# Attention probabilities formed in transposed layout by a second score product, in the first of three stages

## The chip, the cores and the metric

The kernel runs on one core of one Trainium2 chip. The metric is the device time of one execution in microseconds (us). A core has TensorE (matrix products), VectorE, ScalarE and GpSimd, and SyncE, which here only issues transfers. TensorE writes to PSUM, which has 8 banks of 128 x 512 float32.

## The reference

Four layers run one after the other over a batch of 4 sequences of 512 tokens with 512 channels: a cross-attention layer, two recurrent layers, and an attention layer that pools latents. Only the first is touched:

```python
q = hidden_state @ Wq + bq            # 32 heads of 16 channels
k = encoder_hidden_state @ Wk + bk    # 8 key heads, each for 4 query heads
v = encoder_hidden_state @ Wv + bv
scores = jnp.einsum('bkgld,bksd->bkgls', q, k) * scale
scores = scores + encoder_attention_mask[:, :, None, :, :]
attn = jax.nn.softmax(scores, axis=-1)
out = jnp.einsum('bkgls,bksd->bkgld', attn, v)
out = out @ Wo + bo
x = out + hidden_state                # then a layer norm
```

## The kernel before

`layer0` does the first layer batch by batch (b = 0 to 3). Each of the functions `sp`, `pe`, `dve`, `act` and `pool` writes one engine's instructions in program order; nothing is rearranged, and the engines meet only at the semaphores in the code.

In a batch TensorE first projects keys and queries (L278) and values (L282). Queries and keys are split into three bfloat16 parts (L461 to L511) and stacked by transfers into `qs` and `ks`, 96 rows each, so that one bfloat16 product gives float32-like scores.

The attention then runs in 128 steps, one for each of 32 heads and each of `LT` = 4 blocks of 128 queries. In a step TensorE makes the score tile (L313, 128 queries x 512 keys). VectorE adds the mask, negates it and keeps the row minimum, which is minus the row maximum `nmax` (L425, recorded as CUSTOM_DVE_ANT_0 and a short reading). ScalarE takes the exponential and the row sum `den` (L482). TensorE turns four 128 x 128 blocks of the result (`turn`, L303, seven steps behind the scores), and VectorE (L402) or ScalarE (L471), in turn, copies the turned tile from PSUM to `pT`. For every four heads and each of 4 blocks of keys a mixing group (`mix`, L324) multiplies four turned tiles by the values; its four products stand in four column ranges of the array. Every eight heads the reciprocals of the row sums are spread and turned (L409, L413, L333), copied (L489) and multiplied in (L434). Score tiles go round three banks, turned tiles round three others.

After the last step come the output projection (L351), the residual (L450) and the normalisation, which VectorE does at the start of the next batch (L360 to L375), with GpSimd's addition of beta (L502). The loop `for step in range(STEPS)` is in `pe`, `dve` and `act` and sets the order on each.

## Time and profile before

| | us |
|---|---|
| median of 3 runs | 4563.69 (4563.56 to 4566.95) |
| profiled execution, its own time | 4561.62 |
| span of the profile | 4559.8 |
| TensorE, VectorE, ScalarE, GpSimd busy in the span | 3818.1, 2979.0, 1462.1, 1633.6 |

In a profile a row names the line, the engine (PE is TensorE, PEld its loading of weights, DVE VectorE, ACT ScalarE, POOL GpSimd, SP SyncE), the operation and the tiles (output, then inputs; the `l0_` names of this stage are shown as `l_`). A float32 product is recorded as two matmuls, a bfloat16 or float32r product as one. The granted clock is given as a share of TensorE's 2.4 GHz. A busy share is a mean over a stretch, and an engine that is idle while another is full costs nothing.

### The profile page before, as it was taken

To read this page: it belongs to the slowest core of one execution; us is meant where nothing else is said; L and a number is where in the kernel's file an instruction comes from. 1 tells how busy PE (TensorE), PEld (TensorE's weight loads), DVE (VectorE), ACT (ScalarE), POOL (GpSimd) and SP (SyncE) were. 2 spreads that over 40 slices of the span, in tenths; PEclk is the share of its full clock that TensorE was granted. 3 is DMA by queue.
4 is the path that set the end of the run, shared out by engine and by line. 5 is a ranking of instruction groups with operands and counts; after the bars stand their busy time and mean duration, and the time that the engine had idled before them with its cause. 6 is when DMAs were issued, how large, how long until landed. Compare 5 with 4: busy or idle time off the path is not lost. (4 is left out here: it accounts for less than half of the span.)

```text
span 4559.8 us, 45695 instructions
## 1 busy us (share of the span) xinstructions
PE 3818.1 (84%) x15488; PEld 1833.4 (40%) x15488; DVE 2979.0 (65%) x4588; ACT 1462.1 (32%) x3020; POOL 1633.6 (36%) x1455
## 2 busy tenths in 40 slices
PE   6988989578887969878796985769999999989988
PEld 3544545233333423333333332324544544544543
DVE  4776868368997878888787889714812821840660
ACT  5675858111111211111121111103711720641550
POOL 1011010257756656575655655613202202201310
PEclk9999999788888979888897986779999999999999
DMA  5042240211011110101111010123113213212311
GB/s 138 10 90 41 59 80 1 75 37 37 19 37 56 56 64 28 49 35 42 50 46 56 28 60 15 46 114 118 46 64 109 61 46 120 58 57 76 85 45 37
DMA packets 89640, 261.61 MB, mean 57 GB/s; under 512 B 14272, under 2 KB 37696, under 8 KB 72512
## 3 DMA queue, kind: packets, MB, share of 16 engines
q1 hardware_dynamic: 68960, 211.72, 14.6%
q0 software_dynamic: 18432, 37.77, 3.5%
q10 hardware_dynamic: 2016, 9.19, 0.5%
q8 instruction: 124, 2.03, 0.2%
q14 instruction: 108, 0.88, 0.1%
HBM read 208.83 MB, written 49.81 MB: 57 GB/s over the span
## 5 line engine op out<-in xcount | busy, mean ns | idle before, releaser
L1374 POOL TENSOR_TENSOR rw_S<-rw_S,rw_recept 128x512 f32<-128x512 f32 x512 | 728.9, 1431 | 601.0 <-DVE rw_S L1107 545.2
L1107 DVE TENSOR_TENSOR_SCAN rw_S<-rw_decay,rw_s,rw_kv 128x512 f32<-128x512 f32 x512 | 819.3, 1618 | 9.0
L1031 PE MATMUL psum<-rw_xf,rw_w 128*128 128x512 f32 x1280 | 598.2, 617 | 11.0 <-DVE rw_xf L1217 6.4
L482 ACT ACTIVATE l_p<-l_nz,l_nmax 128x512 f32<-128x512 f32 x512 | 365.5, 716 | 63.7 <-DVE l_nmax L425 62.4
L1859 ACT ACTIVATE l_p<-l_nz,l_nmax 128x1024 f32<-128x1024 f32 x256 | 294.4, 1150 | 262.6 <-DVE l_nmax L1779 252.8
L1031 PEld LDWEIGHTS psum<-rw_xf,rw_w 128*128 128x128 f32 x1280 | 245.2, 197 | 322.8 <-issue 309.4
L303 PE MATMUL psum<-ident,l_p 128*128 128x128 f32 x2048 | 324.5, 283 | 47.5 <-ACT l_pT L471 43.8
L1637 PE MATMUL psum<-ident,l_p 128*128 128x128 f32 x2048 | 317.7, 287 | 40.7 <-ACT l_wv L1849 16.2
L425 DVE CUSTOM_DVE_ANT_0 l_nz<-psum,l_mask 128x512 f32<-128x512 f32 x512 | 331.1, 683 | 12.5 <-PE psum L313 8.7
L1101 DVE TENSOR_TENSOR rw_kv<-psum,rw_key 128x1024 f32<-128x1024 f32 x256 | 312.2, 1220 | 29.9 <-PE psum L955 20.3
L955 PE MATMUL psum<-rw_value_parts,rw_pick 32*128 32x512 f32 x1024 | 212.0, 497 | 139.1 <-DVE rw_kv L1101 136.5
L303 PEld LDWEIGHTS psum<-ident,l_p 128*128 128x128 f32 x2048 | 244.1, 144 | 201.5 <-ACT l_pT L471 114.6
L1637 PEld LDWEIGHTS psum<-ident,l_p 128*128 128x128 f32 x2048 | 232.1, 143 | 213.2 <-DVE l_wv L1761 53.7
L1779 DVE CUSTOM_DVE_ANT_0 l_nz<-psum,l_mb 128x1024 f32<-128x1024 f32 x256 | 310.2, 1214 | 3.0 <-PE psum L1650 3.0
L1894 POOL TENSOR_TENSOR l_parts<-l_part,l_parts 128x512 fp32r<-128x512 f32 x48 | 60.8, 1267 | 682.2 <-ACT l_parts L1842 682.2
L966 PE MATMUL psum<-rw_S,rw_places 128*32 128x512 f32 x1024 | 163.9, 713 | 156.0 <-POOL rw_S L1374 156.0
L1828 DVE TENSOR_TENSOR l_att<-psum,l_att 128x512 f32<-128x512 f32 x16 | 9.9, 683 | 420.6 <-PE psum L1719 420.6
L1418 POOL TENSOR_TENSOR rw_xf<-rw_xf,rw_xa 128x512 f32<-128x512 f32 x160 | 227.2, 1447 | 72.7 <-DVE rw_xf L1217 72.7
L313 PE MATMUL psum<-l_ks,l_qs 96*128 96x512 bf16 x512 | 203.6, 401 | 51.3 <-DMA l_qs<-q_parts 29.9
L1907 POOL DMA_DIRECT2D l_stack<-q_parts x192 | 97.2, 506 | 398.1 <-PE psum L1650 389.6
L955 PEld LDWEIGHTS psum<-rw_value_parts,rw_pick 32*128 32x128 f32 x1024 | 86.0, 208 | 348.5 <-DVE rw_kv L1101 184.5
L1711 PE MATMUL psum<-l_oT,l_m 128*128 128x512 f32 x512 | 222.5, 596 | 3.4 <-DVE l_oT L1821 3.4
(205 smaller groups left out, 6191.5 us busy)
## 6 DMA issues: line engine op xcount, KB each, us to landing
rw_w<-in_rw_w SPq DMA_DIRECT2D x64, 1024.0 KB, 4.8
l_stack<-k_parts POOLq DMA_DIRECT2D x192, 128.0 KB, 2.6
k_parts<-l_parts SPq DMA_DIRECT2D x32, 512.0 KB, 2.7
l_part<-in_l_m SPq DMA_DIRECT2D x32, 512.0 KB, 3.4
l_qs<-q_parts SPq DMA_DIRECT2D x96, 128.0 KB, 4.4
l_stack<-q_parts POOLq DMA_DIRECT2D x192, 64.0 KB, 2.3
rw_xf<-x_scratch SPq DMA_DIRECT2D x8, 1024.0 KB, 6.9
rw_x<-x_scratch SPq DMA_DIRECT2D x8, 1024.0 KB, 4.8
```

The costliest lines, as they stand in the source:

```text
L303: mm = pe_.transpose(ps[:, lt * P:(lt + 1) * P], pr[:, N % (3 * LT), s * P:(s + 1) * P], ident[:, :])
L425: dve_.tensor_tensor_reduce(out=nz[:, N % 3, :], in0=bank[N % 3], in1=mask[:, n % LT, :], scale=-1.0, scalar=3.0e38, op0=ALU.add, op1=ALU. ...
L482: act_.activation(pr[:, N % (3 * LT), :], nz[:, N % 3, :], ACT.Exp, scale=-1.0, bias=nmax[:, n:n + 1], accum_out=den[:, n:n + 1]).then_inc ...
L955: mm = pe_.matmul(bank[pair % 2 * 2 + jj % 2], pick[rows, jj // 4, :], value_parts[rows, g % 2, part, :], start=part == 0, stop=part == 1)
L1031: mm = pe_.matmul(ps, weight[:, k, m * P:(m + 1) * P], x[:, k, :], start=k == 0, stop=k == CT - 1)
L1101: dve_.tensor_tensor(kvb[:, :, :], psum[:, pair % 2 * 2 * BANK:(pair % 2 + 1) * 2 * BANK].rearrange("p (a l) -> p a l", a=2), side["key"][ ...
L1107: dve_.tensor_tensor_scan(S[:, T % SLOTS, 1:L + 1], side["decay"][:, g, :], kvb[:, T % 2, :], s0[:, item % B, g, j:j + 1], ALU.mult, ALU.a ...
L1374: pool_.tensor_tensor(S[:, T % SLOTS, 0:L], S[:, T % SLOTS, 0:L], sides[item % 2]["recept"][:, g, :], ALU.mult).then_inc(sem["rS_ready"], 1)
L1418: pool_.tensor_tensor(x, x, xa[:, c, 1:L + 1], ALU.add).then_inc(sem["mixed"], 1)
L1637: mm = pe_.transpose(ps[:, lt * P:(lt + 1) * P], pr[:, (h * LT + lt) % (2 * LT), s * P:(s + 1) * P], ident[:, :])
L1779: dve_.tensor_tensor_reduce(out=nz[:, n % 2, :], in0=psum[:, (n % 2) * 2 * BANK:(n % 2 + 1) * 2 * BANK], in1=mb[:, :], scale=-1.0, scalar= ...
L1859: act_.activation(pr[:, n % (2 * LT), :], nz[:, n % 2, :], ACT.Exp, scale=-1.0, bias=nmax[:, n:n + 1], accum_out=den[:, n:n + 1]).then_inc ...
```

## The change

The probabilities are no longer turned. A head's four query blocks and four key blocks keep their 16 tiles per key head ("group", `QUAD`), but the steps do this:

- The score product and VectorE's masked minimum stay (L337 and L453 of the new file), for the maximum alone; the exponential of that tile, the transposes and the two engines' copies go away.
- GpSimd splits the 16 columns of `nmax` of a group into three bfloat16 parts (`split_top`). TensorE turns these into rows (`row`, 16 small products), and ScalarE copies them into three further rows of `qs`, against three rows of ones in `ks` (`take_rows`).
- A second product with `ks` as weights (`turned`, L359) then gives scores less the maximum, keys in partitions. On 10 of 16 tiles the turned mask is added by two products of an identity with its high and low part in float32r (L362); on the other 6 VectorE adds it (`add_mask`, L465) into `z`. ScalarE's exponential writes `pT` directly, without a row sum.
- The values get columns of ones, so a mixing group gives the denominators too. VectorE copies its bank (`take_part`); every second group a fold (`fold`, four products) puts denominators and numerators apart, and VectorE takes the reciprocal of the whole tile and multiplies (`normalised`).
- The turned tiles start at step 22 instead of 7. Scores have two banks, everything else of the stage four in a ring. The turned mask is one more input of 1 MB, loaded in the setup and again for each later batch. GpSimd's beta additions stand behind the first `split_top`, its bias additions behind the second.

```diff
+        maskT = sb("l0_maskT", [P, LT, L])
+        maskr = sb("l0_maskr", [P, LT, 2, L], F32R)
+        identr = sb("l0_identr", [P, P], F32R)
+        identb = sb("l0_identb", [P, P], BF16)
+        pick = sb("l0_pick", [P, 2, P // 2])
...
-        qs = sb("l0_qs", [6 * HD, QH, L], BF16)
-        ks = sb("l0_ks", [6 * HD, KVH, L], BF16)
-        vp = sb("l0_vp", [P, LT, KVH, 3 * HD])
-        nz = sb("l0_nz", [P, 3, L])
-        pr = sb("l0_p", [P, 3 * LT, L])
-        pT = sb("l0_pT", [P, TURNED, L])
+        qs = sb("l0_qs", [6 * HD + 3, QH, L], BF16)
+        ks = sb("l0_ks", [6 * HD + 3, KVH, L], BF16)
+        vp = sb("l0_vp", [P, LT, KVH, 2 * HD])
+        nz = sb("l0_nz", [P, 2, L])
+        z = sb("l0_z", [P, 3, L])
+        pT = sb("l0_pT", [P, SLOTS0, L])
+        part = sb("l0_part", [P, 2, L])
         nmax = sb("l0_nmax", [P, QH * LT])
-        den = sb("l0_den", [P, QH * LT])
-        rden = sb("l0_rden", [P, QH * LT])
-        rdx = sb("l0_rdx", [P, LT, P])
+        left = sb("l0_left", [P, 2, 2, QUAD])
...
-            return TURN0 + m // LT * 4 * LT + 4 * LT + LAG0 - 1 + 2 * (m % LT)
-
+
+            return TURN0 + m * HEADS_K + HEADS_K - 1 + LAG0
+
+        def fold_step(c):
+            return mix_step((2 * c + 2) * LT - 1) + 2
+
+        def on_dve(k):
+
+            s, q = divmod(k % QUAD, HEADS_K)
+            return q == 0 or (q == 2 and s % 2 == 1)
...
+        takes = sorted([(k + TURN0, 0, ("turned", k)) for k in range(NT)]
+                       + [(row_step(g), 1, ("row", g)) for g in range(KVH)]
+                       + [(fold_step(c), 2 + i, (what, c)) for c in range(CT) for i, what in enumerate(("den", "num"))]
+                       + [(STEPS + lt, 0, ("out", lt)) for lt in range(LT)])
+        place = {what: at for at, (_, _, what) in enumerate(takes)}
+        TAKES = len(takes)
...
-                sp_.wait_ge(sem["z_ready"], (b + 1) * NT)
+                sp_.wait_ge(sem["max_ready"], (b + 1) * NT)
                 sp_.dma_start(mask[:, :, :], t["mask"][b + 1]).then_inc(sem["mask_loaded"], 16)
+                sp_.wait_ge(sem["z_ready"], (b + 1) * ND)
+                sp_.dma_start(maskT[:, :, :], t["maskT"][b + 1]).then_inc(sem["maskT_loaded"], 16)
...
+            def row(g):
+                G = b * KVH + g
+                ps = t_bank(("row", g))
+                pe_.wait_ge(sem["top_ready"], 3 * G + 3)
+                for q in range(HEADS_K):
+                    for lt in range(LT):
+                        mm = pe_.matmul(ps[32 * q:32 * q + 3, lt * P:(lt + 1) * P], top[:, G % 2, q * LT + lt, :], identb[:, :],
+                                        start=True, stop=True)
+                mm.then_inc(sem["row_mm"], 1)
+
+            def turned(k):
+                g, i = divmod(k, QUAD)
+                s, q = divmod(i, HEADS_K)
+                ps = t_bank(("turned", k))
+                if s == 0:
+                    pe_.wait_ge(sem["row_ready"], (b * KVH + g) * HEADS_K + q + 1)
+                if k == 0:
+                    pe_.wait_ge(sem["high_ready"], (b + 1) * LT)
+                    pe_.wait_ge(sem["low_ready"], (b + 1) * LT)
+                mm = pe_.matmul(ps, ks[:, g, s * P:(s + 1) * P], qs[:, g * HEADS_K + q, :], start=True, stop=on_dve(k))
+                if not on_dve(k):
+                    for n in range(2):
+                        mm = pe_.matmul(ps, identr[:, :], maskr[:, s, n, :], start=False, stop=n == 1)
+                mm.then_inc(sem["turned_mm"], 1)
+
             def mix(m):
-                group, s = divmod(m, LT)
-                c, odd = divmod(group, 2)
-                if odd == 0 and s == 0 and b * CT + c >= 2:
-                    pe_.wait_ge(sem["oT_ready"], b * CT + c - 1)
-                last = b * NT + (group * 4 + 3) * LT + s
-                pe_.wait_ge(sem["pT_dve" if s % 2 else "pT_act"], last // 2 + 1)
-                for q in range(4):
-                    mm = pe_.matmul(bank[6 + c % 2][32 * q:32 * q + 32, :],
-                                    vp[:, s, head(group * 4 + q) // HEADS_K, odd * HD:(odd + 2) * HD],
-                                    pT[:, (b * NT + (group * 4 + q) * LT + s) % TURNED, :], start=odd == 0 and s == 0,
-                                    stop=odd == 1 and s == LT - 1)
+                g, s = divmod(m, LT)
+                G = b * KVH + g
+                if s == 0 and G >= 2:
+                    pe_.wait_ge(sem["part_taken"], G - 1)
+                pe_.wait_ge(sem["p_ready"], b * NT + (m + 1) * HEADS_K)
+                for q in range(HEADS_K):
+                    mm = pe_.matmul(bank[6 + G % 2][32 * q:32 * q + 32, :], vp[:, s, g, :],
+                                    pT[:, (b * NT + m * HEADS_K + q) % SLOTS0, :], start=s == 0, stop=s == LT - 1)
                 mm.then_inc(sem["mix_mm"], 1)
-                if odd == 1 and s == LT - 1:
-                    pe_.wait_ge(sem["rdx_ready"], b * CT + c + 1)
-                    ps = t_bank(("norm", c))
-                    for lt in range(LT):
-                        mm = pe_.matmul(ps[:, lt * P:(lt + 1) * P], rdx[:, lt, :], ident[:, :], start=True, stop=True)
-                    mm.then_inc(sem["spread_mm"], 1)
+
+            def fold(c):
+                pe_.wait_ge(sem["part_taken"], b * KVH + 2 * c + 2)
+                for u, what in ((1, "den"), (0, "num")):
+                    ps = t_bank((what, c))
+                    for odd in range(2):
+                        mm = pe_.matmul(ps[64 * odd:64 * odd + 64, :], pick[:, u, :], part[:, odd, :], start=True, stop=True)
+                    mm.then_inc(sem[f"{what}_mm"], 1)
...
+            def add_mask(k):
+                D = b * ND + added[k] - 1
+                dve_.wait_ge(sem["turned_mm"], b * NT + k + 1)
+                if b and k == 0:
+                    dve_.wait_ge(sem["maskT_loaded"], 16 * b)
+                if D >= 3:
+                    pb, pd = divmod(D - 3, ND)
+                    dve_.wait_ge(sem["p_ready"], pb * NT + added.index(pd + 1) + 1)
+                dve_.tensor_tensor(z[:, D % 3, :], ring_bank(b, ("turned", k)), maskT[:, k % QUAD // HEADS_K, :],
+                                   ALU.add).then_inc(sem["z_ready"], 1)
+
+            def take_part(g):
+                G = b * KVH + g
+                dve_.wait_ge(sem["mix_mm"], (G + 1) * LT)
+                if G >= 2:
+                    dve_.wait_ge(sem["num_mm"], G // 2)
+                dve_.tensor_copy(part[:, g % 2, :], bank[6 + G % 2]).then_inc(sem["part_taken"], 1)
 
             def normalised(c):
-                dve_.wait_ge(sem["rdT_done"], b * CT + c + 1)
-                dve_.wait_ge(sem["mix_mm"], b * NQ + (c + 1) * 2 * LT)
+                dve_.wait_ge(sem["den_mm"], b * CT + c + 1)
+                if b or c:
+                    dve_.wait_ge(sem["oT_ready"], b * CT + c)
+                dve_.reciprocal(rdT[:, :], ring_bank(b, ("den", c))).then_inc(sem["rdT_ready"], 1)
+                dve_.wait_ge(sem["num_mm"], b * CT + c + 1)
+                dve_.wait_ge(sem["rdT_ready"], b * CT + c + 1)
                 if b and c == 0:
                     dve_.wait_ge(sem["wo_mm"], b * LT)
-                dve_.tensor_tensor(oT[:, c, :], bank[6 + c % 2], rdT[:, :], ALU.mult).then_inc(sem["oT_ready"], 1)
+                dve_.tensor_tensor(oT[:, c, :], ring_bank(b, ("num", c)), rdT[:, :], ALU.mult).then_inc(sem["oT_ready"], 1)
...
+            if b:
+                act_.wait_ge(sem["maskT_loaded"], 16 * b)
+            for s in range(LT):
+                act_.activation(maskr[:, s, 0, :], maskT[:, s, :], ACT.Copy).then_inc(sem["high_ready"], 1)
+
+            def exponent(k):
                 K = b * NT + k
...
+                if on_dve(k):
+                    act_.wait_ge(sem["z_ready"], b * ND + added[k])
+                    scores = z[:, (b * ND + added[k] - 1) % 3, :]
+                else:
+                    act_.wait_ge(sem["turned_mm"], K + 1)
+                    scores = ring_bank(b, ("turned", k))
+                if K >= SLOTS0:
+                    act_.wait_ge(sem["mix_mm"], (K - SLOTS0) // HEADS_K + 1)
+                act_.activation(pT[:, K % SLOTS0, :], scores, ACT.Exp).then_inc(sem["p_ready"], 1)
+
+            def take_rows(g):
+                G = b * KVH + g
+                act_.wait_ge(sem["row_mm"], G + 1)
+                if b:
+                    act_.wait_ge(sem["turned_mm"], (b - 1) * NT + (g + 1) * QUAD)
+                for q in range(HEADS_K):
+                    act_.activation(qs[6 * HD:6 * HD + 3, g * HEADS_K + q, :], ring_bank(b, ("row", g))[32 * q:32 * q + 3, :],
+                                    ACT.Copy).then_inc(sem["row_ready"], 1)
...
+            def split_top(g):
+                G = b * KVH + g
+                tops, lefts = top[:, G % 2, :, :], left[:, G % 2, :, :]
+                whole = nmax[:, g * QUAD:(g + 1) * QUAD]
+                pool_.wait_ge(sem["max_ready"], b * NT + (g + 1) * QUAD)
+                if G >= 2:
+                    pool_.wait_ge(sem["row_mm"], G - 1)
+                pool_.tensor_copy(tops[:, :, 0], whole).then_inc(sem["top_ready"], 1)
+                for n in (1, 2):
+                    pool_.wait_ge(sem["top_ready"], 3 * G + n)
+                    pool_.tensor_tensor(lefts[:, n - 1, :], whole if n == 1 else lefts[:, 0, :], tops[:, :, n - 1],
+                                        ALU.subtract).then_inc(sem["left_ready"], 1)
+                    pool_.wait_ge(sem["left_ready"], 2 * G + n)
+                    pool_.tensor_copy(tops[:, :, n], lefts[:, n - 1, :]).then_inc(sem["top_ready"], 1)
+
+            for g in range(KVH):
+                split_top(g)
+                if b and g == 0:
+                    finish_x(b - 1)
+                if g == 1:
+                    pool_.wait_ge(sem["x_loaded"], 16 * (b + 1))
+                    for m in range(LT):
+                        pool_.tensor_tensor(xin[:, m, :], xin[:, m, :], bo[:, :], ALU.add).then_inc(sem["xb_ready"], 1)
             if b == B - 1:
```

On TensorE, in the middle of a batch, the order before is this (L303 the transposes, L313 a score, L324 a mixing group):

```order
L303 MATMUL psum<-ident,l_p 128x128 [waits pT_act]
L303 MATMUL psum<-ident,l_p 128x128 x3
L313 MATMUL psum<-l_ks,l_qs 128x512 [waits z_ready]
L303 MATMUL psum<-ident,l_p 128x128 [waits pT_dve]
L303 MATMUL psum<-ident,l_p 128x128 x3
L313 MATMUL psum<-l_ks,l_qs 128x512 [waits z_ready]
L324 MATMUL psum<-l_pT,l_vp 32x512 [waits pT_act]
L324 MATMUL psum<-l_pT,l_vp 32x512 x3
```

After the change, at the place where a group's rows are made (L337 a score, L359 a turned product, L362 the identities, L346 the rows, L372 a mixing group):

```order
L337 MATMUL psum<-l_ks,l_qs 128x512 [waits max_ready]
L359 MATMUL psum<-l_qs,l_ks 128x512 [waits p_ready]
L346 MATMUL psum<-l_identb,l_top 3x128 [waits top_ready,p_ready]
L346 MATMUL psum<-l_identb,l_top 3x128 x15
L337 MATMUL psum<-l_ks,l_qs 128x512 [waits max_ready]
L372 MATMUL psum<-l_pT,l_vp 32x512 [waits p_ready]
L372 MATMUL psum<-l_pT,l_vp 32x512 x3
L359 MATMUL psum<-l_qs,l_ks 128x512 [waits z_ready]
L362 MATMUL psum<-l_maskr,l_identr 128x512 x2
L337 MATMUL psum<-l_ks,l_qs 128x512 [waits max_ready]
L359 MATMUL psum<-l_qs,l_ks 128x512 [waits row_ready,p_ready]
```

Between two scores there stand now one long product or three, where four transposes stood. Mixing groups stand at every fourth step; before they stood at every second step for eight steps and not in the next eight.

On VectorE, before, in the middle of a batch:

```order
L425 ISA l_nz,l_nmax<-psum,l_mask 128x512 [waits p_ready,scores_mm]
L425 ISA l_nmax 128x1
L402 COPY l_pT<-psum 128x512 [waits mix_mm,turn_mm]
L425 ISA l_nz,l_nmax<-psum,l_mask 128x512 [waits p_ready,scores_mm]
L425 ISA l_nmax 128x1
```

After the change, at a fold:

```order
L473 COPY l_part<-psum 128x512 [waits mix_mm]
L453 ISA l_nz,l_nmax<-psum,l_mask 128x512 [waits max_ready,scores_mm]
L453 ISA l_nmax 128x1
L465 TENSOR_TENSOR l_z<-psum,l_maskT 128x512 [waits p_ready,turned_mm]
L453 ISA l_nz,l_nmax<-psum,l_mask 128x512 [waits max_ready,scores_mm]
L453 ISA l_nmax 128x1
L479 RECIPROCAL l_rdT<-psum 128x512 [waits den_mm]
L484 TENSOR_TENSOR l_oT<-psum,l_rdT 128x512 [waits rdT_ready,num_mm]
L453 ISA l_nz,l_nmax<-psum,l_mask 128x512 [waits max_ready,scores_mm]
```

The copies of every second step have become mask additions, and the reciprocal of 128 x 512 elements stands ahead of the next masked minimum.

## Rows read from the trace of the kernel before

**Rows 1.** Windows: us, each engine's busy us (instructions), PEclk, DMA share, GB/s.

```profile
249.00:266.00 17.00, 8.56 (x27) 4.62 (x28) 15.82 (x38) 9.05 (x23) 8.10 (x6) 0.50 0.87 138
274.00:403.00 129.00, 118.26 (x849) 68.53 (x848) 109.44 (x294) 111.36 (x285) 5.00 (x4) 1.00 0.13 44
```

**Rows 2.** Timeline (start, us, instruction), ends of the first and second batch's attention.

```profile
57.05 0.69 DVE L425 CUSTOM_DVE_ANT_0 l_nz<-psum,l_mask 128x512 f32<-128x512 f32 x1 [6.75 <-PE psum L313]
...
208.18 14.00 PE L351 MATMUL psum<-l_wo,l_oT 128*128 128x512 f32 x32 [1.41 <-DVE l_oT L434]
...
258.13 0.68 DVE L425 CUSTOM_DVE_ANT_0 l_nz<-psum,l_mask 128x512 f32<-128x512 f32 x1
...
405.07 0.69 DVE L434 TENSOR_TENSOR l_oT<-psum,l_rdT 128x512 f32<-128x512 f32 x1 [3.81 <-ACT l_rdT L489]
405.81 1.55 PE L351 MATMUL psum<-l_wo,l_oT 128*128 128x512 f32 x3 [1.41 <-DVE l_oT L434]
```

**Rows 3.** Timeline of TensorE's products within the first batch.

```profile
120.59 1.07 PE L324 MATMUL psum<-l_pT,l_vp 128*32 128x512 f32 x8
121.58 0.66 PE L303 MATMUL psum<-ident,l_p 128*128 128x128 f32 x4
122.08 0.38 PE L313 MATMUL psum<-l_ks,l_qs 96*128 96x512 bf16 x1
122.30 0.60 PE L303 MATMUL psum<-ident,l_p 128*128 128x128 f32 x4
122.73 0.38 PE L313 MATMUL psum<-l_ks,l_qs 96*128 96x512 bf16 x1
123.05 1.07 PE L324 MATMUL psum<-l_pT,l_vp 128*32 128x512 f32 x8
```

**Rows 4.** Groups, 258 to 406 us: busy us, mean ns | idle before, releaser.

```profile
L482 ACT ACTIVATE l_p<-l_nz,l_nmax 128x512 f32<-128x512 f32 x128 | 91.4, 717 | 16.5 <-DVE l_nmax L425 16.1
...
L303 PE MATMUL psum<-ident,l_p 128*128 128x128 f32 x512 | 81.1, 283 | 12.0 <-ACT l_pT L471 11.1 <-DVE l_pT L402 0.9
...
L324 PE MATMUL psum<-l_pT,l_vp 128*32 128x512 f32 x256 | 33.5, 603 | 0.0
```

**Rows 5.** Waits, 258 to 406 us: us in total, times, longest.

```profile
PEld psum L303 <- ACT l_pT L471: 28.8, 35, 1.2
```

**Rows 6.** Timeline of TensorE in the third stage (L1650 is float32r).

```profile
3612.84 0.71 PE L1650 MATMUL psum<-l_stack 96*128 96x512 f32 x2
3613.39 0.60 PE L1637 MATMUL psum<-ident,l_p 128*128 128x128 f32 x4
...
3614.68 0.71 PE L1650 MATMUL psum<-l_stack 96*128 96x512 f32 x2
3615.32 0.63 PE L1663 MATMUL psum<-l_wv,l_v 128*32 128x512 f32 x3
```

**Rows 7.** Timeline of VectorE in the second batch.

```profile
268.01 0.69 DVE L402 COPY l_pT<-psum 128x512 f32<-128x512 f32 x1
268.61 0.68 DVE L425 CUSTOM_DVE_ANT_0 l_nz<-psum,l_mask 128x512 f32<-128x512 f32 x1
...
269.22 0.68 DVE L425 CUSTOM_DVE_ANT_0 l_nz<-psum,l_mask 128x512 f32<-128x512 f32 x1
```

**Rows 8.** GpSimd: a small copy (ns min/median/max), and a dependent pair's second.

```profile
L1409 POOL COPY rw_xa<-rw_prev x16: 186/188/1126, 850.6 to 2967.1; 128x4 f32<-128x4 f32 x16
...
1.19 0.29 POOL L1937 TENSOR_SCALAR_AFFINE_SELECT ident<-ident 128x128 f32<-128x128 f32 x1 [0.24 <-POOL ident L1935]
```

**Rows 9.** Groups: reciprocals on VectorE, first and third stage.

```profile
L409 DVE RECIPROCAL l_rden<-l_den 128x32 f32<-128x32 f32 x16 | 5.5, 342 | 0.0
...
L1768 DVE RECIPROCAL l_rden<-l_den 128x16 f32<-128x16 f32 x16 | 3.9, 243 | 0.0
```

**Rows 10.** Timeline of VectorE ahead of the second batch's attention.

```profile
256.57 1.63 DVE L375 TENSOR_TENSOR l_x<-l_x,l_gamma 128x512 f32<-128x512 f32 x1
```

**Rows 11.** Window of the setup's loads; the last number is GB/s.

```profile
14.00:18.00 4.00, 0.00 (x0) 0.00 (x0) 0.00 (x0) 0.00 (x0) 0.00 (x0) 1.00 1.04 407
```

More of the change, by code:

```diff
@@ L199, in layer0 @@
[L199 to L209 removed]
+        NQ = KVH * LT
+        ROW0 = QUAD + 4
+        TURN0 = QUAD + 6
@@ L211, in emptied_by @@
+        TAKES = len(takes)
         def emptied_by(at):
             b, i = divmod(at, TAKES)
-            signal, n = emptied[i]
-            return signal, b * EMPTIED[signal] + n
+            _, _, (what, n) = takes[i]
+            if what == "turned":
+                return ("z_ready", b * ND + added[n]) if on_dve(n) else ("p_ready", b * NT + n + 1)
+            if what == "row":
+                return "row_ready", (b * KVH + n + 1) * HEADS_K
+            return {"den": ("rdT_ready", b * CT + n + 1), "num": ("oT_ready", b * CT + n + 1),
+                    "out": ("x_summed", b * LT + n + 1)}[what]
@@ L336, in pe @@
+            def fold(c):
[5 more added lines that the diff above has]
+                    mm.then_inc(sem[f"{what}_mm"], 1)
             for step in range(STEPS):
                 if 0 <= step - TURN0 < NT:
-                    turn(*divmod(step - TURN0, LT))
+                    turned(step - TURN0)
+                if step in row_at:
+                    row(row_at[step])
```

180 lines of the change are left out of this document (69 added, 111 removed).

## The prediction

> **What bounds the kernel now.** The change touches the first stage only, so I read that stage batch by batch: the windows view for which engine is full, the timeline for where a batch's attention begins and ends, the groups for counts, and the timeline again for the distance from one start to the next. Such distances ("pitch" below), and not the durations in the rows, add up on an engine, because instructions overlap.
>
> In the middle of a batch TensorE is busy 118.3 of 129 us, ScalarE 111.4, VectorE 109.4, at the full granted clock (1.00, its 2.4 GHz level) [rows 1]. So no engine has much slack. From the first masked score to the first product of the output projection a later batch takes 405.81 - 258.13 = 147.7 us and the first batch 208.18 - 57.05 = 151.1 us, for 128 steps of one score tile each [rows 2]. The first is longer because ScalarE is still splitting queries when the scores start.
>
> TensorE's pitches [rows 3]: a score product 0.22 us (122.08 to 122.30), four transposes 0.43 (122.30 to 122.73), a mixing group of four heads 0.99 (120.59 to 121.58), and 0.10 more between a score and a mixing group (122.73 to 123.05 is 0.32). There are 128 x 4 transposes and 32 mixing groups of 8 records in a batch [rows 4]. That is 128 x 0.65 + 32 x 1.09 = 118 us of TensorE work in 147.7. The mixing groups stand close together in half of the steps, where TensorE is the limit; in the other half the two other engines are, and the transposes wait for ScalarE's copies [rows 5]. That unevenness is what an even spread could win back.
>
> **The change part by part, in a batch.** *Removed:* 512 transposes (55 us of TensorE), 64 copies on each of VectorE and ScalarE, the readings of the sum on ScalarE. *Added on TensorE:* 128 turned score products, of the same 512 columns in bf16 as the score: 0.22 each. Of 16 tiles of a group 10 get the mask by two identity products: 160 products of 512 columns in float32r. The third stage has this type: two of them stand between 3612.84 and 3613.39, where transposes follow (0.55), and between 3614.68 and 3615.32, where a mixing group follows (0.64) [rows 6]. The first of each pair comes right behind short transposes and the second in the second pair pays the 0.10 before a mixing group, so 0.32 is the upper end and 0.22 the lower; between longer products there is time to load the weights, and I take 0.23. Sixteen row products of 128 columns in a group lie between a quarter of 0.22 (0.055) and a transpose's 0.11: 0.9 to 1.8 us, I take 1.4. A fold is two pairs of float32 products, which I price like a mixing group's, 1.0 each: 2.0.
>
> A full group of 16 steps is then 32 x 0.22 + 20 x 0.23 + 4 x 1.09 + 1.4 = 17.4 us on TensorE, or 1.09 a step; before it was 0.92. VectorE: 16 masked scores, 6 mask additions, one copy, each at a pitch of 0.61 [rows 7]: 14.0 us. ScalarE: 16 exponentials and 4 row copies, at most 0.72 each [rows 4]: 14.4. TensorE becomes the bound and the work taken from ScalarE was beside it: it is costed at nothing, and would show only if TensorE's group fell below 14.4.
>
> The batch, step by step:
> - Filling. The first turned product now stands at step 22 instead of the first transpose at step 7. Meanwhile VectorE goes at 0.61: 16 x 0.61 = 9.8. Then GpSimd splits the maxima in five small operations that wait for each other. The rows have 0.19 to 0.29 for a small operation and 0.24 between two that depend [rows 8]: 1.9 to 2.4, I take 2.2. Row products 1.4, first row copy 0.6 and its handing on: 14.5. Behind these waits stand scores 20 and 21 only.
> - Steps 22 to 127. 212 score and turned products x 0.22 = 46.6; 66 tiles with identity pairs x 0.46 = 30.4; 25 mixing groups x 1.09 = 27.3; 6 row groups 8.4; 3 folds 6.0: 118.7. Two waits come on top. At each fold VectorE takes the reciprocal of a whole 128x512 tile. Before, 32 columns took 342 ns and 16 took 243 [rows 9], so 6.2 ns a column: 0.24 + 496 x 0.0062 = 3.3 us. Behind it are the next masked scores, for which TensorE has two banks; the fold's own 2.0 us and two steps of work cover part, and 1 to 3 us remain: 3 x 2 = 6. And where a mixing group and a tile with identities follow each other, VectorE idles and TensorE then waits for it: playing eight steps through with these pitches gives 8.4 instead of 8.0. Thirteen such stretches: 5.2 (0 to 5). Sum 129.9.
> - Steps 128 to 149, turned tiles only: 22 x 0.22 + 14 x 0.46 + 6 x 1.09 + 1.4 = 19.1.
> - The end: last turned tile and its exponential 0.38 + 0.72 [rows 3, 4] = 1.1, mixing 1.0, copy 0.8, denominators 1.1, reciprocal 3.3, product 0.7 [rows 2], handing on 0.5: 8.5.
>
> Together 14.5 + 129.9 + 19.1 + 8.5 = 172.0, against 147.7: +24.3, and +20.9 in the first batch. Before the attention of a later batch VectorE has one addition less (0.6), and its last product with gamma no longer meets GpSimd's beta additions, which stand now behind the first split: it took 1.63 where such an operation takes 0.69 [rows 10], so 1.5 less in all. The new casts and subtractions of the mask lie beside the 14.5 us of filling. The setup loads one more MB; the queues moved 407 GB/s there [rows 11]: 2.6. The later loads of the turned mask have the next projection as cover. Sum: 3 x (24.3 - 1.5) + 20.9 + 2.6 = 91.9.
>
> The profiled execution took 4561.6 us (span 4559.8), 2 under the median of 4563.7. 4561.6 + 91.9 = 4653.5; against the median's level 4655, or +2.0%.
>
> The weighed rule: VectorE: DVE Perf Modes, in the Trainium skill (walkthrough of the 8-slice pipeline), says that Reciprocal is an iterative divide with a repeat count of 8, on a 0.96 GHz clock. By that 512 columns would be an estimated 4.3 us and not 3.3; three folds and the end would each be 1.0 longer, 16 in all, and the sum 4671. The 6.2 ns a column that the two rows give are less than that rule's 8.3, so the sum stays by the rows.
>
> **The rivals.**
> - *The clock.* At the start of each attention the clock is at 0.50 (1.2 GHz) after TensorE's idle time, and comes back some 8 us into it [rows 1]. Now 14.5 us of bare scores, 0.22 of each 0.61, follow; if that keeps or brings back the low level for another 17 us of full work, half of it is lost: 8.5 x 4 = 34, 4689. For it: TensorE is emptier there than before. Against: at half clock the scores fill 0.43 of 0.61.
> - *Identity products are dearer.* At 0.32: 160 x 0.09 = 14.4 a batch, 4712. If they went through twice as float32 does (0.43), +0.20 x 160 x 4 = 128, 4783; the pair of 0.55 speaks against it.
> - *Faster: products overlap.* If a 512-column product cost less than 0.177, a group on TensorE (52 of them plus 6.8 us of mixing, rows and folds) would fall under VectorE's 16.0 (14.0 and half of a fold's 4.0), and the even spread would win: 14.5 + 106 + 15.8 + 8.5 = 144.8, so -4.4 in three batches, -6.3 in the first, +2.6: 4545. The row of 0.22 speaks against it, but no row has two such bf16 products next to each other.
> - *No change:* waits and work would have to cancel; it needs about 0.18 too.
>
> On the faster rival: TensorE: Matmul & The Clock Gate, in the Trainium skill (back-to-back issue gap), gives a sustained 131 ns per load and 512-column product. By it the group would be an estimated 13.6 us and the kernel faster, as in that rival. The score's 0.22 here is much longer.
>
> **How the numbers follow.** The forecast has 0.58; the clock 0.15; dearer identities 0.15, twice through 0.03; other slower courses 0.01; faster 0.05; no change 0.03. About 0.2% is what a measurement can tell. Low end: no uneven waits (-5.2), 1 us at each reciprocal (-3), rows at their cheapest (-3): -11 a batch, 4611. High end: dear identities and rows +18 a batch: 4727. Some of the faster side is left out. Range 4605 to 4725. Slower 0.92, same 0.03, faster 0.05.
>
> **What would show it.** After: first masked score to first output product about 172 us; TensorE's busy share of the middle above 95%; starts of identity products 0.23 apart; a whole-tile reciprocal of 3.3 us with a wait of TensorE behind it; ScalarE no longer near the bound; first turned product 14 to 15 us behind the first masked score. I am wrong if identity products start 0.13 apart or 0.4, if TensorE waits for ScalarE's rows at each group, or if the clock row of the first 30 us of a batch stays at 0.50.

## The result, and the profile after

The changed kernel took 4668.6 us (4665.5 to 4669.9, 4 runs), the kernel before 4563.9 on the same chip: ratio 1.0227, 95% interval 1.0209 to 1.0245. It is slower by 105 us where 92 were forecast. The profiled execution's span is 4667.6. The first stage ends at 917.0 in place of 814.6 us, so 102.4 of it lie there. The two profiled spans differ by 107.8, so some 5 us appear in the later stages, whose code is the same. The medians differ by 104.7 only, so a part of the 5 is the spread between executions; what brings the rest was not found.

The windows of the second batch answer to [rows 1] (us, busy us and instructions of PE, PEld, DVE, ACT and POOL, PEclk, DMA share, GB/s): filling, middle, tail, end, output projection.

```profile
275.00:297.00 22.00, 13.14 (x38) 2.54 (x38) 20.29 (x60) 4.54 (x9) 10.59 (x13) 0.51 0.89 137
297.00:428.00 131.00, 122.29 (x667) 46.59 (x666) 108.42 (x267) 75.80 (x134) 14.56 (x37) 0.98 0.14 39
428.00:447.00 19.00, 18.24 (x112) 7.12 (x111) 6.75 (x11) 13.42 (x25) 1.08 (x5) 0.98 0.16 56
447.00:456.00 9.00, 4.10 (x24) 1.29 (x21) 4.74 (x3) 1.12 (x3) 0.00 (x0) 1.00 0.35 118
456.00:472.00 16.00, 15.41 (x32) 6.28 (x31) 2.62 (x4) 0.00 (x0) 0.00 (x0) 0.89 0.00 0
```

ScalarE is far from full, as forecast. TensorE is at 93% of the middle, where above 95% was forecast, and VectorE at 83%: neither is quite full. And the last row has a clock of 0.89 on work that the change doesn't touch.

The filling, on TensorE (answers to [rows 2, 3]), from the window in which the second batch's first turned product starts:

```profile
293.18 1.23 PE L337 MATMUL psum<-l_ks,l_qs 96*128 96x512 bf16 x2 [0.18 <-DVE l_nmax L453]
294.58 1.23 PE L337 MATMUL psum<-l_ks,l_qs 96*128 96x512 bf16 x2 [0.17 <-DVE l_nmax L453]
295.74 0.62 PE L346 MATMUL psum<-l_identb,l_top 128*3 128x128 bf16 x16
296.29 1.03 PE L337 MATMUL psum<-l_ks,l_qs 96*128 96x512 bf16 x2
297.14 0.61 PE L359 MATMUL psum<-l_qs,l_ks 99*128 99x512 bf16 x1
```

At the low clock the scores go in pairs, by their two banks, 1.40 us apart (293.18 to 294.58), 0.70 a score where 0.61 was forecast. Sixteen row products are done in 0.62. GpSimd's split between them (answers to [rows 8]):

```profile
293.80 0.21 POOL L578 CAST l_top<-l_nmax 128x16 bf16<-128x16 f32 x1 [3.81 <-DVE l_nmax L453]
294.10 0.22 POOL L581 TENSOR_TENSOR l_left<-l_nmax,l_top 128x16 f32<-128x16 f32 x1
294.38 0.21 POOL L584 CAST l_top<-l_left 128x16 bf16<-128x16 f32 x1
294.68 0.22 POOL L581 TENSOR_TENSOR l_left<-l_left,l_top 128x16 f32<-128x16 f32 x1
294.96 0.21 POOL L584 CAST l_top<-l_left 128x16 bf16<-128x16 f32 x1
```

Five dependent operations in 1.4 us. Further in, at the full clock, the pitches of TensorE at a row group and behind it:

```profile
328.63 0.38 PE L337 MATMUL psum<-l_ks,l_qs 96*128 96x512 bf16 x1
328.85 0.38 PE L359 MATMUL psum<-l_qs,l_ks 99*128 99x512 bf16 x1
328.87 0.81 PE L362 MATMUL psum<-l_maskr,l_identr 128*128 128x512 f32 x2
329.52 0.39 PE L337 MATMUL psum<-l_ks,l_qs 96*128 96x512 bf16 x1
329.75 0.38 PE L359 MATMUL psum<-l_qs,l_ks 99*128 99x512 bf16 x1
330.06 0.42 PE L346 MATMUL psum<-l_identb,l_top 128*3 128x128 bf16 x16
330.57 0.39 PE L337 MATMUL psum<-l_ks,l_qs 96*128 96x512 bf16 x1
```

Scores and turned products stand 0.22 apart, a tile with its identities takes 0.67 (328.85 to 329.52), so a pair costs 0.45 (0.465 by the median), and a row group 0.5 instead of 1.4. The fold on VectorE, and the end of the same batch (answers to [rows 9, 2]):

```profile
339.24 0.68 DVE L453 CUSTOM_DVE_ANT_0 l_nz<-psum,l_mask 128x512 f32<-128x512 f32 x1
339.85 0.08 DVE L453 DVE_READ_ACCUMULATOR2_ANT l_nmax<- 128x1 f32 x1
339.85 3.35 DVE L479 RECIPROCAL l_rdT<-psum 128x512 f32<-128x512 f32 x1
343.29 0.69 DVE L484 TENSOR_TENSOR l_oT<-psum,l_rdT 128x512 f32<-128x512 f32 x1
343.90 0.68 DVE L453 CUSTOM_DVE_ANT_0 l_nz<-psum,l_mask 128x512 f32<-128x512 f32 x1
```

```profile
448.50 1.06 PE L372 MATMUL psum<-l_pT,l_vp 128*32 128x512 f32 x8 [0.69 <-ACT l_pT L533]
450.38 1.94 PE L381 MATMUL psum<-l_part,l_pick 128*64 128x512 f32 x8 [0.81 <-DVE l_part L473]
455.71 15.70 PE L400 MATMUL psum<-l_wo,l_oT 128*128 128x512 f32 x32 [3.40 <-DVE l_oT L484]
```

The reciprocal holds VectorE for 3.35 us. The output projection takes 15.70 for the 14.00 of before [rows 2]. The waits of 297 to 428 us (total, times, longest), in place of [rows 5]; a wait of PEld is one of the weight load, which overlaps the product before it:

```profile
PEld psum L337 <- DVE l_nmax L453: 22.4, 54, 1.1
DVE l_nz L453 <- PE psum L337: 20.7, 33, 1.3
PEld psum L359 <- ACT l_pT L533: 15.8, 19, 0.8
```

TensorE and VectorE wait for each other about equally. That looks like two engines tied by the two score banks, and not like one bound; experiment 7 gives the scores a third one.

### The profile page after: what moved, and what is told of

Read it like the earlier page. It is cut to its first block and busy times, and to the rows that moved or that the text cites. A ratio compares the mean times of both kernels' runs of the same rounds, so it can differ in the third digit from the quotient of the medians.

```text
span 4667.6 us, 44260 instructions
## 1 busy us (share of the span) xinstructions
PE 3923.2 (84%) x15104; PEld 1752.5 (38%) x15104; DVE 3006.8 (64%) x4524; ACT 1327.8 (28%) x2380; POOL 1687.6 (36%) x1631
## 3 DMA queue, kind: packets, MB, share of 16 engines
q1 hardware_dynamic: 69536, 215.92, 14.5%
## 5 line engine op out<-in xcount | busy, mean ns | idle before, releaser
L453 DVE CUSTOM_DVE_ANT_0 l_nz<-psum,l_mask 128x512 f32<-128x512 f32 x512 | 339.6, 687 | 94.9 <-PE psum L337 91.8
L1713 PE MATMUL psum<-ident,l_p 128*128 128x128 f32 x2048 | 318.2, 287 | 40.1 <-ACT l_wv L1925 16.0
L1713 PEld LDWEIGHTS psum<-ident,l_p 128*128 128x128 f32 x2048 | 232.6, 143 | 212.7 <-DVE l_wv L1837 53.7
L337 PE MATMUL psum<-l_ks,l_qs 96*128 96x512 bf16 x512 | 219.1, 431 | 72.6 <-DVE l_nmax L453 34.5
L362 PE MATMUL psum<-l_maskr,l_identr 128*128 128x512 f32 x640 | 266.8, 499 | 0.0
L1795 PE MATMUL psum<-l_part,l_p 128*128 128x512 f32 x512 | 220.8, 593 | 3.1 <-ACT l_p L1961 3.1
L359 PE MATMUL psum<-l_qs,l_ks 99*128 99x512 bf16 x512 | 197.6, 391 | 15.3 <-ACT l_qs L541 7.1
```

The lines of the kernel that those rows point to most:

```text
L362: mm = pe_.matmul(ps, identr[:, :], maskr[:, s, n, :], start=False, stop=n == 1)
L453: dve_.tensor_tensor_reduce(out=nz[:, N % 2, :], in0=bank[N % 2], in1=mask[:, n % LT, :], scale=-1.0, scalar=3.0e38, op0=ALU.add, op1=ALU. ...
L1713: mm = pe_.transpose(ps[:, lt * P:(lt + 1) * P], pr[:, (h * LT + lt) % (2 * LT), s * P:(s + 1) * P], ident[:, :])
L1795: mm = pe_.matmul(bank[m], h1[2 * q + k][:, m * P:(m + 1) * P], m2s[q % 2][:, k, :], start=q == 0 and k == 0, stop=q == MT // 2 - 1 and k ...
```

## The experiments

All are against the kernel before on the same chip (4563.6 for experiments 1, 2, 3 and 5, 4565.2 for 4, 6, 7 and 8, 4566.5 for 9 to 12, and 4563.9 for the changed kernel itself). A difference to the changed kernel's 4668.6 is one of medians from different groups, so 1 to 3 us of it mean nothing. "Group" is the time of 16 turned tiles in the middle of a batch, 18.2 to 18.3 in the changed kernel without a fold and 21.5 with one. "End" is the time from the last turned product to the first product of the output projection.

**1. All turned masks on VectorE.**

```diff
-            return q == 0 or (q == 2 and s % 2 == 1)
+            return True
```

> The changed kernel with the mask of all 16 tiles of a group added by VectorE and no identity products: the same result by other work. Theory (TensorE's added products set the pace, but VectorE is close behind): a group on VectorE becomes 16 x 0.61 x 2 + 0.61, plus 2.0 of a fold, 22.1 us, more than TensorE's 19.9 of now; the middle 146 instead of 131 us, the tail 13 instead of 19: +10 a batch, 4708. Rival (only TensorE's work counts, VectorE has room): 160 products x 0.22 x 4 less, about 4528.

Measured: 4751.4, ratio 1.0415 (1.0397 to 1.0432). A group takes 20.1 to 21.6, as 32 passes of 0.61 and a copy ask (20.2), but 24.9 with a fold: a full VectorE hides nothing of the reciprocal. TensorE, now often idle, gets a mean clock of 0.77 here:

```profile
310.00:400.00 90.00, 72.62 (x335) 15.34 (x334) 86.55 (x209) 47.29 (x77) 15.17 (x33) 0.77 0.26 65
```

So identity products are right against VectorE alone, and VectorE's pass is not free either. The price of its being full was put too low by 43 us.

**2. No mask on the turned tiles** (the mask reaches only the maximum; the identity products and `add_mask` are left out, while the mask's parts are still made).

```diff
-            return q == 0 or (q == 2 and s % 2 == 1)
+            return False
...
-                if not on_dve(k):
+                if False:
```

> The changed kernel without the mask in the second score product: neither identity products nor VectorE's additions (the maximum still sees the mask). Theory: TensorE's group falls to about 12, VectorE's to 12.3 with its share of a fold, ScalarE's is 12: a group in about 13.5 instead of 19.9, tail 13 instead of 19, a batch 126 instead of 173: about 4480, under the kernel of before. Rival (the waits between engines, rows and score banks cost the time, not the mask's work): at most 20 us a batch less, 4590 or more.

Measured: 4538.3, ratio 0.9943 (0.9928 to 0.9958). Adding the mask a second time costs 130 us, more than the whole loss; without it the layout would gain 0.6%. The theory's 4480 was missed by 58, though: a batch takes 138 to 141 us and not 126. A group without a fold is 13.7 with 12.0 of TensorE work in it, so 1.7 of waiting stay even here, a group with a fold is 17.0 to 18.5, and the output projections take 15.5 to 17.0.

**3. One identity product for each tile** (the mask's high part alone, the low part left out).

```diff
-                    for n in range(2):
-                        mm = pe_.matmul(ps, identr[:, :], maskr[:, s, n, :], start=False, stop=n == 1)
+                    mm = pe_.matmul(ps, identr[:, :], maskr[:, s, 0, :], start=False, stop=True)
```

> The changed kernel with the low part of the mask left out of TensorE's sum: one identity product instead of two, 80 fewer in a batch. Theory: TensorE's group falls by 2.2 to under VectorE's 16.0, so a group takes 16.5 to 17 instead of 19.9, the tail 3 less: -18 to -22 a batch, 4580 to 4600. Rival (VectorE already sets the pace): tail only, 4655.

Measured: 4635.0, ratio 1.0156 (1.0141 to 1.0171). Of 80 x 0.23 = 18.4 us of TensorE work a batch, only 5.5 to 7.5 were won (6.7 in the second); the rest of the 33.6 us is 6.5 of the output projections, which experiment 4 comes back to. In the middle of the second batch:

```profile
303.00:420.00 117.00, 101.36 (x589) 30.98 (x588) 99.36 (x240) 70.11 (x124) 11.43 (x34) 0.99 0.07 28
```

TensorE and VectorE are equally busy, 87% and 85%. Work taken from one of them runs largely into waits for the other. A small part, some 1.2 us a batch, is the clock: one group with a fold takes 22.0 and the other 20.8, and a stretch at 1.2 GHz lies in the longer one.

**4. A copy in place of the reciprocal** (nothing is normalised).

```diff
-                dve_.reciprocal(rdT[:, :], ring_bank(b, ("den", c))).then_inc(sem["rdT_ready"], 1)
+                dve_.tensor_copy(rdT[:, :], ring_bank(b, ("den", c))).then_inc(sem["rdT_ready"], 1)
```

> The changed kernel with the reciprocal of the whole 128x512 tile (3.36 us) replaced by a plain copy of it (about 0.7 us), so the first stage is not normalised. Theory (the long reciprocal is what TensorE waits for at each fold, and its idle time at a batch's end is what brings the low clock into the output projection): three folds of a batch lose a wait of about 1.9 us each, the end gets 2.7 shorter (8.75 to about 6.1), and the output projection loses its low clock (1.6): about -10 a batch, 4668.6 - 40 = 4629. Rival (the waits at the folds are the general coupling of two engines that are nearly equally full, and would only move): the end and the projection alone, -4.3 a batch, 4651. A third reading: the low clock behind the end stays although the idle time is 2.7 shorter; then 1.6 a batch less is won, 4635.

Measured: 4625.3, ratio 1.0132 (1.0117 to 1.0147): -43, the first theory. The middle of the second batch goes from 130.4 to 124.1, the end from 8.75 to 6.14. The second batch's end on TensorE:

```profile
434.08 1.94 PE L381 MATMUL psum<-l_part,l_pick 128*64 128x512 f32 x8 [0.81 <-DVE l_part L473]
436.81 14.00 PE L400 MATMUL psum<-l_wo,l_oT 128*128 128x512 f32 x32 [0.79 <-DVE l_oT L484]
```

The output projection is back at 14.00. The granted clock of its first 3 us, in the changed kernel and then here:

```profile
456.00:459.00 3.00, 3.00 (x5) 1.11 (x5) 0.00 (x0) 0.00 (x0) 0.00 (x0) 0.52 0.00 0
```

```profile
437.00:440.00 3.00, 3.00 (x8) 1.33 (x8) 0.00 (x0) 0.00 (x0) 0.00 (x0) 1.00 0.00 0
```

It is the 1.2 GHz level after 3.40 us of idle time, and the full level after 0.79. In the changed kernel the long reciprocal is thus followed by two costs, the wait and the low clock of the work behind it. But the length of the wait alone doesn't decide the clock. In experiment 3 TensorE stands still for the same 3.40 us at each of the four ends, and all four projections keep the full level:

```profile
441.54 14.00 PE L399 MATMUL psum<-l_wo,l_oT 128*128 128x512 f32 x32 [3.40 <-DVE l_oT L483]
```

The changed kernel's third batch is like that too (14.00 after 3.40). A short wait kept the full level in all twelve ends of experiments 4, 11 and 12 (0.8 us or less); what brings the low one after a long wait in some ends and not in others stays open.

**5. The kernel before, with its mixing groups spread evenly.**

```diff
-            return TURN0 + m // LT * 4 * LT + 4 * LT + LAG0 - 1 + 2 * (m % LT)
+            return TURN0 + m // LT * 4 * LT + 3 * LT + LAG0 + (0, 4, 7, 10)[m % LT]
```

> The kernel of before with its mixing groups spread: at turns 15, 19, 22 and 25 behind a group's first instead of 18, 20, 22 and 24, nothing else. Theory (half of the steps had TensorE as the limit and the other half ScalarE and VectorE; each has about 0.92 to 0.94 of work a step): a step of 0.97 to 1.0 instead of 1.12, about -12 us a batch, 4515. Rival (ScalarE's 0.94 a step and its coupling to the transposes set the pace all along): within 10 us of before, 4555 to 4564.

Measured: 4558.0, ratio 0.9988 (0.9979 to 0.9997). A later batch goes from 147.7 to about 146.1. The sentence of the prediction that unevenness "is what an even spread could win back" was worth 5 us, not the 50 that the idle time seemed to hold. Transposes still wait for ScalarE's copies, 20.9 us of the second batch where it was 28.8 [rows 5].

**6. Eight of 16 tiles masked by VectorE instead of six.**

```diff
-            return q == 0 or (q == 2 and s % 2 == 1)
+            return q % 2 == 0
```

> The changed kernel with 8 instead of 6 of 16 turned tiles masked by VectorE and 8 instead of 10 by identity products. By group that is 0.9 us less on TensorE and 1.2 more on VectorE, which then has 16 x 0.61 + 8 x 0.61 + 0.7 + half of a fold's 4.0 = 17.3 against some 16.1 on TensorE. Theory (both engines are near the bound, and what is taken from one stands in the other's way): no gain, 4665 to 4685, I take 4672, with waits moved from VectorE to TensorE. Rival (TensorE alone sets the pace, so every identity pair is worth its 0.46): 6.6 groups x 0.9 = -6 a batch, 4645. Other rival (slope as between 6 and 16 tiles on VectorE, 82.7 us for ten): +17, 4685.

Measured: 4656.9, ratio 1.0199 (1.0182 to 1.0216), -12, between the theory's 4665 to 4685 and the first rival's 4645. TensorE's work falls by 0.9 a group and the group by 0.4 (17.84); half the saving turns into waits. The tail, where VectorE has room, gives all of it (18.8 at the full clock to 17.7).

**7. Three score banks, a ring of three for the rest** (the scores' waits and bank numbers follow).

```diff
-            return bank[2 + (b * TAKES + place[what]) % 4]
+            return bank[3 + (b * TAKES + place[what]) % 3]
```

> The changed kernel with three PSUM banks for the scores and a ring of three for all the rest, instead of two and four. Theory (two score banks tie TensorE to VectorE: while the clock is low a masked minimum starts 0.70 apart instead of 0.61, and in the middle TensorE waits about 22 us of 131 for the masked minimum before last): the filling gets 1.4 shorter and the middle 3 to 6: -6 a batch, 4645. Rival (the ring needs its four banks as much; the waits of the turned products for ScalarE and for the reciprocal grow by what the others shrink, a reciprocal alone holding one bank of three for 3.4 us): no gain or slower, 4665 to 4690.

Measured: 4700.1, ratio 1.0295 (1.0279 to 1.0310): slower than the rival allowed. The filling did what the theory said (14.5 to 12.8 us, scores 0.61 apart at the same low clock, so two banks did make the 0.70). But the tail grew to 21.0, the middle to 134 to 143, where a reciprocal or the four row copies hold one bank of three. The first two rows are the waits of 280 to 490 us, the third is of the second batch's middle alone (308 to 443), where the changed kernel has 22.4, 54 and 1.1:

```profile
PE psum L359 <- ACT l_qs L541: 10.5, 14, 1.4
PE psum L359 <- DVE l_rdT L479: 5.8, 3, 1.9
PEld psum L337 <- DVE l_nmax L453: 6.1, 23, 0.3
```

So the third score bank took away most of the wait for the masked minima, and a group without a fold still takes 18.4. The smaller ring brought waits of its own, so this doesn't tell what either number of banks costs by itself. It shows that a bank moved from one use to the other moves the waits.

**8. The transposed layout without the maximum** (a quarter of the score exponentiated; 12 of 16 tiles masked by VectorE).

```diff
-                if step in row_at:
-                    row(row_at[step])
-                if step < NT:
-                    scores(step)
...
-                act_.activation(pT[:, K % SLOTS0, :], scores, ACT.Exp).then_inc(sem["p_ready"], 1)
+                act_.activation(pT[:, K % SLOTS0, :], scores, ACT.Exp, scale=0.25).then_inc(sem["p_ready"], 1)
```

> The transposed layout without the maximum: no first score product, no masked minimum, no split, no rows. The exponential takes a quarter of the score instead of the score less its maximum, so the attention weights are others. 12 of 16 tiles masked by VectorE, 4 by identities, turned products from the first step. Theory (the price of the changed kernel is the maximum, which needs a score tile, a VectorE pass and the long filling): a group has on TensorE 16 x 0.22 + 8 x 0.23 + 4.4 + 1.0 = 10.7, on VectorE 12 x 0.61 + 0.7 + 2.0 = 10.0, on ScalarE 16 x 0.62 = 9.9; with some coupling 11.5, so 92 + 2 of start and tail + 8.7 of end = 103 a batch against 173: 4668.6 - 280 = 4390. Rival (three engines that are equally full couple as badly as two did, 12.5 to 13 a group): 111 to 115 a batch, 4420 to 4437. Rival (the low clock at the start of each attention now falls on dense work): up to 4 more a batch, 4406.

Measured: 4455.4, ratio 0.9760 (0.9746 to 0.9775); 4390 was expected. Some 40 of the missing 65 us are the folds, as a group with one takes 14.7 and one without 11.7, and an end of 9 to 10.7, as the first rival had it (112 to 114 a batch). Against them stands a later start of the turned products, 12.2 us in the first batch and 5.4 to 6.8 in each later one, counted to where the changed kernel has its first masked score; some 5 us come back behind the stage. The row that shows the late start in the second batch:

```profile
240.98 1.01 PE L356 MATMUL psum<-l_qs,l_ks 96*128 96x512 bf16 x2 [18.49 <-POOL l_maskr L557]
```

GpSimd's low parts, costed at nothing in the changed kernel because they lay beside the filling, are now the last thing that the first turned product waits for.

**9. The kernel before, with the spread of 5 and the beta additions begun behind all four gamma products.**

```diff
-                pool_.wait_ge(sem["x_scaled"], b * LT + m + 1)
+                pool_.wait_ge(sem["x_scaled"], (b + 1) * LT)
```

> The kernel before with two things of the change that need nothing of the new layout: mixing groups spread over four instead of two steps' distance (alone: 4558.0), and GpSimd's beta additions begun only when VectorE has made all four products with gamma. Theory (GpSimd's additions slow the VectorE products that they overlap, so that the attention of a later batch starts 1 to 1.5 us late): 3 x 1.3 = 4 us less than with the spread alone, 4554. Rival (the additions now overlap the first masked minima and slow those as much): 4558.

Measured: 4556.7, ratio 0.9980 (0.9971 to 0.9989). The gamma products' mean over the stage is 796 ns, where the kernel before has 1045, and the later attentions start 34.1 us behind their first projection instead of 35.1:

```profile
L375 DVE TENSOR_TENSOR l_x<-l_x,l_gamma 128x512 f32<-128x512 f32 x16 | 12.7, 796 | 0.5
```

With the reference's computation whole, this version and experiment 5 are the only ones ahead of the kernel before, by 0.2 and 0.1%. That the late beta itself pays is shown by these rows; in the times its 3 us can't be told from nothing, as the two intervals overlap.

**10. Experiment 8 with the mask's parts made ahead of the splitting of keys and queries.**

```diff
+                if I == b * NTILE:
...
+                    for s in range(LT):
+                        act_.activation(maskr[:, s, 0, :], maskT[:, s, :], ACT.Copy).then_inc(sem["high_ready"], 1)
```

> The kernel without the maximum, with the mask's high and low parts made ahead of the splitting of keys and queries instead of behind it. Exponential of a quarter of the score, as there. In that kernel (4455) the first turned product of a later batch waits 18.5 us for GpSimd's low parts, 5.9 us longer than VectorE's normalisation lasts. Theory (work that lay beside the filling lost its cover when the filling went): most of the 5.9 comes back, less what the later splitting of keys and queries costs, 3 to 5 us a batch: 4440. Rival (the splitting on GpSimd is the chain that sets the start, and 4.9 us put ahead of it delays it by as much): 4455 or a little more.

Measured: 4435.5, ratio 0.9710 (0.9695 to 0.9725), -20. The first turned product starts 10 to 12 us earlier; about half of that goes again as the queries are stacked later (first to last turned product 107 to 109 us, before 103 to 104).

**11. The reciprocal in quarters.**

```diff
+        def num_step(c):
+            return fold_step(c) + (3 if c < CT - 1 else 0)
...
+            def inverse(c, i):
...
+                dve_.reciprocal(rdT[:, cols], ring_bank(b, ("den", c))[:, cols]).then_inc(sem["rdT_ready"], 1)
```

> The changed kernel with each fold's reciprocal made in four pieces of 128 columns. In the middle the pieces stand behind the masked minima of four steps, with the numerators' product three steps and the multiplication four steps behind the denominators; at the end each piece is followed by its multiplication and the output products of its queries. Theory (it is the length of the one operation that makes TensorE wait, not its sum): each of three folds loses about 1.2 of its 1.9 us of waiting (-3.5 a batch), the end goes from 8.75 to about 5.7, and the output projection keeps the full clock (-1.6): -8.2 a batch, 4668.6 - 33 = 4636. Rival (VectorE's total is what binds, and four pieces cost more than one): the folds gain nothing, only the end and the clock, 4650.

Measured: 4674.7, ratio 1.0238 (1.0224 to 1.0252), where the changed kernel has 1.0227 (1.0209 to 1.0245): no difference that can be told, and neither reading. The end went from 8.75 to 5.95 us and every output projection kept the full clock, as expected. The middle grew to 133.8 to 141.4. TensorE at the first fold of the second batch:

```profile
343.08 0.39 PE L345 MATMUL psum<-l_ks,l_qs 96*128 96x512 bf16 x1
346.38 1.97 PE L388 MATMUL psum<-l_part,l_pick 128*64 128x512 f32 x4 [2.90 <-DVE l_rdT L490]
348.28 0.61 PE L367 MATMUL psum<-l_qs,l_ks 99*128 99x512 bf16 x1
348.68 0.63 PE L345 MATMUL psum<-l_ks,l_qs 96*128 96x512 bf16 x1
```

The numerators' product, placed three steps behind, is the fourth taker of the ring after the denominators, so its bank is the very one that the last quarter still reads: 2.9 us of standstill, at each of the twelve folds in the middle. Behind it the scores' pitch shows the low clock, 0.40 or more in place of 0.22. So this doesn't tell whether short pieces pay in the middle; it tells that they pay at the end. What the four ends and projections won, 17.7 us, the middles lost again.

**12. Both 6 and 11.**

> The changed kernel with both: reciprocals in four pieces, and 8 instead of 6 of 16 tiles masked by VectorE (which alone gave 4656.9, -12). Theory (the gains are of different kinds and add): 4624. Rival (both live on VectorE's slack, so that the second gives nothing): 4636 or above. Other reading: with no burst on VectorE the better split pays more than alone, below 4615.

Measured: 4666.1, ratio 1.0215 (1.0201 to 1.0229), -9 against experiment 11, and far from the theory's 4624, as experiment 11 did not reach the 4636 that it starts from. The other split still gains nearly what it gained alone, upon the same standstill of 2.9 us at each fold.

## Why the prediction held, and which of its steps did not

By batch, the forecast and what the trace has (kernel after; second batch where they differ):

| | forecast | measured |
|---|---|---|
| filling | 14.5 | 14.5 |
| middle: work | 118.7 | 114.6 |
| middle: waits at reciprocals | 6 | 6.3 |
| middle: other waits | 5.2 | 9.5 |
| tail | 19.1 | 19.4 |
| end | 8.5 | 8.75 |
| total | 172.0 | 173.1 |

The work is 212 x 0.2225 + 66 x 0.465 + 25 x 1.09 + 6 x 0.5 + 3 x 1.97, the measured pitches, 114.0 with some 0.6 of changes between kinds; the waits at reciprocals are the middle's difference to experiment 4, and the last wait term is what is left there (124.1 - 114.6). Experiment 4 also takes 8 us of work a batch from VectorE, so the line between the two wait terms is a rough one. The forecast's tail adds up to 19.2 by its own terms, not 19.1.

- **The bound** held in direction only. "TensorE becomes the bound" was said of a group of 17.4 beside 14.0 on VectorE. It is 16.6 of work in 18.2, with 93% busy in place of "above 95%". Experiment 3 shows that a saving on TensorE alone is worth less than half of itself in a batch, and experiment 6 the same for work moved from TensorE to VectorE. What failed is the term "Thirteen such stretches: 5.2": found by playing eight steps through, it is 9.5. What the waits come from in detail stays open; a third score bank, taken from the ring, did not shorten a group (experiment 7).
- **Row products** were mis-sized: 1.4 a group, while 0.5 was measured. I had bounded them by a quarter of a score's column time from below, 0.9 for sixteen. They stand in four column ranges, like a mixing group's products, and sixteen of them take little more than two score products (0.44), so they overlap further than the lower bound allowed; that the column ranges are the reason was not tested. That miss and the coupling hid each other by luck, -5.4 and +4.3 us a batch.
- **The filling** came out to 0.1 by luck, as three misses cancel: 16 scores at the low clock 11.2 instead of 9.8 (two banks, experiment 7), the split 1.4 instead of 2.2, the rest 1.9 instead of 2.5.
- **The identity products** at 0.23 were right (20 of them are 4.6 us a group), and experiment 2 shows that the second mask decides the sign: without it 0.9943.
- **The reciprocal** was right: 3.35 us for 3.3 from two small ones. The Trainium skill, in VectorE: DVE Perf Modes (walkthrough of the 8-slice pipeline), gives eight repeats for it, by its clock of 0.96 GHz an estimated 4.3 us; the trace does not agree. Experiment 4 puts its whole price at 43 us, the low clock of the projections (6.5) among them.
- **A term that I did not have**: the clock after the end. The rival on the clock looked at a batch's start only. There the low level did last 3 to 10 us longer than before, in every batch 2 to 4 us into the turned tiles, at a small price. But behind 3.4 us of idle time at the end it also came into the output projection: to the next batch's first product, and in the last batch to the start of the last product, 16.6, 16.6, 14.9 and 16.5 us for 14.9, 14.9, 14.9 and 13.4, in all 6.5. Experiment 4, with a shorter idle time, and experiment 3, with the same, are both at the old values in every batch, so the idle time is not the whole cause. In three of the four batches 3.4 us at the low level also lie in the middle or at the start of the tail (425.4 to 428.8 us in the second, granted clock 0.57 from 425 to 429); experiment 4 has none, and its tail is 18.8 for 19.4.
- **The faster rival** did not come: turned product and score stand 0.22 apart. TensorE: Matmul & The Clock Gate of the Trainium skill (back-to-back issue gap) has a sustained 131 ns for 512 columns; the trace does not agree.
- **Outside**: the first projection starts 3.8 us later (2.6 forecast), the later attentions start 2.4, 1.6 and 1.5 earlier behind their projection (1.5 each forecast), the first 0.8, and experiment 9 shows the part of the beta additions by itself, 1.0 each.

Together: batches +98.5 (93.8 forecast), setup +3.8, ahead of the attentions -6.3, output projections +6.5: 102.5, as the stage's end shows, plus up to 5 us of the later stages that stay open.

## What to carry to other kernels

Before work is moved so that it must be added twice (here the mask, once for the maximum and once for the probabilities), price the second addition alone: it was 130 us, and all the rest of the change gained 25. When two engines are both above 80% busy, as here, count a saving on one of them as half or less: it was 7 of 18 us. And look at the clock of what follows a long operation at the end of a stage. Here pieces that the next stage could begin on took the end from 8.75 to 5.95 us and kept the full clock, while in the middle the same pieces held the ring bank that TensorE needed next.

## What was not expected of the hardware

- Sixteen products of 128 columns with 3 output columns each, in four column ranges, take 0.50 to 0.52 us together to the start of the next product at the full clock and 0.56 at the low one, while four 128x128 transposes take 0.43 [rows 3].
- 3.4 us of idle time on TensorE at a batch's end was followed by 3.4 to 6.8 us at 1.2 GHz in three ends of four in the changed kernel, but in none of four in experiment 3. 0.8 us or less was followed by none in experiments 4, 11 and 12.
- A quarter reciprocal (128x128) takes 0.95 us by its record and starts the next operation 0.87 later, so four pieces cost 3.5 us, little more than one of 3.35.
